# Layer norm in two parts at both joints of a macaron block, the deviation by ScalarE's square root, the last output weights split and folded on VectorE

### What does this kernel compute?

```python
def _layernorm(x, axis=-1, eps=1e-05):
    m = jnp.mean(x, axis=axis, keepdims=True)
    v = jnp.var(x, axis=axis, keepdims=True)
    return (x - m) / jnp.sqrt(v + eps)

# x: (4, 512, 128) float32. ffn: a mixture of experts in both projections of an attention layer
def _L0_ffn_ref(x, q_w, k_w, v_w, o_w, sel_v_w, sel_o_w, route_scale):   # H = 8 heads, E = 8 experts, top 2
    gate_v = _get_sel_gate(x, sel_v_w, rs)      # sigmoid, top 2 of 8, normalised, dense [B, S, H, E]
    gate_o = _get_sel_gate(x, sel_o_w, rs)
    q = jnp.einsum('bsd,hpd->bhsp', x, q_w.reshape(H, P, D))
    k = jnp.einsum('bsd,hpd->bhsp', x, k_w.reshape(H, P, D))
    xv = jnp.einsum('bsd,hedp->bshep', x, v_w.reshape(H, E, D, P))
    v = jnp.einsum('bshep,bshe->bhsp', xv, gate_v)
    att = jax.nn.softmax(jnp.einsum('bhqp,bhkp->bhqk', q, k) * SCALE, axis=-1)
    ctx = jnp.einsum('bhqk,bhkp->bqhp', att, v)
    weighted = ctx[:, :, :, None, :] * gate_o[..., None]
    return jnp.einsum('bshep,hepd->bsd', weighted, o_w.reshape(H, E, P, D))

x = L0_attn_x
x = x + 0.5 * _L0_ffn_ref(_layernorm(x), ...)
x = x + _L0_attn_ref(_layernorm(x), ...)        # 16 heads of 8
x = x + 0.5 * _L0_ffn_ref(_layernorm(x), ...)   # the same weights
return x
```

### What does the change do?

The four tiles' normalisation is cut into parts: tiles 0 to 2 and tile 3 at the first joint, tiles 0, 1 and tiles 2, 3 at the second. Each part has its own aggregation, square root, reciprocal, normalisation, transposes (with three spins between the parts) and copies. The inverse deviation is no longer GpSimd's power but ScalarE's square root with VectorE's reciprocal; ScalarE is made to load the table of the square root ahead and that of the exponential behind it. In the first layer head 7's output weights are split by VectorE in place of GpSimd, head 6's first folds go to VectorE as head 7's did, and one clearing of `alone` leaves slot 31 for the joint. The spins are 14 and 8 instead of 24 and 12 at the joints, 4 instead of 5 ahead of the stack, 36 instead of 40 ahead of the gates.

```diff
-BEFORE_NORM, BEFORE_STACK, BEFORE_ATTENTION, BEFORE_GATES = 24, 5, 8, 40
+BEFORE_NORM, BETWEEN_PARTS, BEFORE_STACK, BEFORE_ATTENTION, BEFORE_GATES = (14, 8), 3, 4, 8, 36
+NORM_PARTS = (((0, QT),), ((0, QT - 1), (QT - 1, QT)), ((0, QT // 2), (QT // 2, QT)))
+SPLIT_PARTS = (((0, QT),), ((0, QT - 1), (QT - 1, QT)), ((0, QT),))
+COPY_PARTS = (((0, QT),), ((0, QT),), ((0, QT // 2), (QT // 2, QT)))
+DVE_SPLIT_SLOTS = (QT * H, QT * H + 1)
+DVE_FOLDS = (H - 2, H - 1, 2 * H - 1)
-STACK_SLOTS, ALONE_SLOTS = (7, 11), (20, 25, 31)
+STACK_SLOTS, ALONE_SLOTS = (7, 11), (20, 25)
...
+            def prep_transpose(n, rings):
+                for i, (a, b) in enumerate(NORM_PARTS[n]):
+                    o = take("transposes", part_number(n, i), (rings[i],))
+                    if a > 0:
+                        for _ in range(BETWEEN_PARTS):
+                            mm(place("spin", spun[-1])[:], xhl[0][:, 0, 0:P], mh[:, 0, 0:4, :], start=True, stop=True)
+                    for k in range(a, b):
+                        pe.wait_ge(xn_ready, QT * n + k + 1)
+                        last = tr(o[:, k * P:(k + 1) * P], xn[:, k, :], ident[:])
+                    last.then_inc(xt_mm, 1)
...
+            def tables_for(function):
+                i = next(columns_left)
+                activation(tables[:, i:i + 1], eps[:], function)
+
+            def deviations(n):
+                for i, (a, b) in enumerate(NORM_PARTS[n]):
+                    act.wait_ge(mv_ready, through(NORM_PARTS, n - 1) + i + 1)
+                    activation(sd[:, a:b], mv[:, a:b, 1], ACT.Sqrt, bias=eps[:]).then_inc(sd_ready, 1)
...
+            tables_for(ACT.Sqrt)
+            deviations(1)
+            tables_for(ACT.Exp)
             prep(1)
...
-            def normalise(n):
-                dve.wait_ge(rstd_ready, n + 1)
-                for k in range(QT):
+            def invert(n, i):
+                a, b = NORM_PARTS[n][i]
+                dve.wait_ge(sd_ready, through(NORM_PARTS, n - 1) + i + 1)
+                own.link(v.reciprocal(rstd[:, a:b], sd[:, a:b]))
+
+            def normalise(n, i):
+                for k in range(*NORM_PARTS[n][i]):
                     v.tensor_scalar(xn[:, k, :], xs[:, k, :], mv[:, k, 0:1], rstd[:, k:k + 1],
                                     ALU.subtract, ALU.mult).then_inc(xn_ready, 1)
...
+            def split_last_outputs(half):
+
+                e = slice(half * G, (half + 1) * G)
+                dve.wait_ge(wo_lo, 2 * (H - 1))
+                dve.wait_ge(wo_hi, 2 * (H - 1) + half + 1)
+                v.tensor_tensor(wo[:, (H - 1) % 2, 1, e, :], rawo[:, (H - 1) % 2, e, :],
+                                wo[:, (H - 1) % 2, 0, e, :].bitcast(F32), ALU.subtract).then_inc(wo_lo, 1)
...
-                if j % H == H - 1:
+                if j in DVE_FOLDS:
                     own.link(last)
                     a = ot[:, u % 3, :]
                     last = v.tensor_tensor(a[:, 0:2 * D], a[:, 0:2 * D], a[:, 2 * D:4 * D], ALU.add)
...
-            for k in range(QT):
+            for k in range(QT - 1):
 
                 dve.wait_ge(o_fold, FULL - QT + k + 1)
                 last = tile_statistics(k)
             own.link(last)
-            aggregate()
-            normalise(1)
+            aggregate(*NORM_PARTS[1][0])
+            invert(1, 0)
+            dve.wait_ge(o_fold, FULL)
+            own.link(tile_statistics(QT - 1))
+            aggregate(*NORM_PARTS[1][1])
+            normalise(1, 0)
+            invert(1, 1)
+            normalise(1, 1)
             commit_x(1)
...
-            def rstd_(n):
-                pool.wait_ge(mv_ready, n + 1)
-                own.link(g_.tensor_tensor(ve[:], mv[:, :, 1], eps[:], ALU.add))
-                g_.tensor_tensor(rstd[:], ve[:], ph[:], ALU.pow).then_inc(rstd_ready, 1)
-
...
-                if 1 <= k < 3 and 1 <= g <= H:
+                if 1 <= k < 3 and 1 <= g < H:
                     split_outputs(g - 1, k - 1)
```

More of the change, by code:

```diff
@@ L65 @@
 HEADS_STEP = 8
-ALONE_ORDER = ((1, 0), (1, 1), (0, 1), (0, 0))
+ALONE_ORDER = ((1, 0), (1, 1), (0, 0), (0, 1))
 TILES_OF = ((0, 1), (2, 3))
@@ L81, in queries, with through, columns, part_number @@
     return S if j < H else OWN
+def through(parts, n):
+    return sum(len(p) for p in parts[:n + 1])
+def columns(part):
+    return slice(part[0] * P, part[1] * P)
+def part_number(n, i):
+    return through(NORM_PARTS, n - 1) + i
+def norm_of(part):
+    return next(n for n in range(len(NORM_PARTS)) if part < through(NORM_PARTS, n))
 def gate_tiles(f):
@@ L135, in macaron_kernel @@
         rsb = sb("rsb", [P, 2 * H])
-        ph = sb("ph", [P, QT])
-        eps = sb("eps", [P, QT])
+        eps = sb("eps", [P, 1])
         tick = sb("tick", [P, 1])
+        tables = sb("tables", [P, 6])
         xn = sb("xn", [P, QT, D])
@@ L144, in macaron_kernel @@
         mv = sb("mv", [P, QT, 2])
-        ve = sb("ve", [P, QT])
+        sd = sb("sd", [P, QT])
         rstd = sb("rstd", [P, QT])
@@ L219, in macaron_kernel @@
                              "wv_lo_first wo_hi wo_lo").split())
-        (mv_ready, rstd_ready, xn_ready, xt_mm, xt_ready, x_hi, prep_done, lg_mm, lg_exp, value_gates, output_weights) = (
-            sem(n) for n in ("mv_ready rstd_ready xn_ready xt_mm xt_ready x_hi prep_done lg_mm lg_exp value_gates "
+        (mv_ready, sd_ready, xn_ready, xt_mm, xt_ready, x_hi, prep_done, lg_mm, lg_exp, value_gates, output_weights) = (
+            sem(n) for n in ("mv_ready sd_ready xn_ready xt_mm xt_ready x_hi prep_done lg_mm lg_exp value_gates "
                              "output_weights").split())
@@ L362, in _ @@
             mm, tr = nc.tensor.matmul, nc.tensor.transpose
-            age = {}
+            age, spun = {}, []
             def take(what, i, ring):
@@ L380, in released @@
                 elif what == "transposes":
-                    pe.wait_ge(x_hi, i + 1)
-                    pe.wait_ge(xt_ready, i + 1)
+                    pe.wait_ge(x_hi, through(SPLIT_PARTS, norm_of(i)))
+                    pe.wait_ge(xt_ready, through(COPY_PARTS, norm_of(i)))
                 elif what == "logits":
@@ L432, in split3 @@
                 return mm(o, lo, rhi, start=False, stop=True)
-            def prep_transpose(n, ring):
-                o = take("transposes", n, ring)
-                for k in range(QT):
-                    pe.wait_ge(xn_ready, QT * n + k + 1)
-                    last = tr(o[:, k * P:(k + 1) * P], xn[:, k, :], ident[:])
-                last.then_inc(xt_mm, 1)
+            def prep_transpose(n, rings):
[8 more added lines that the diff above has]
+                    last.then_inc(xt_mm, 1)
             def prep_logits(f, ring):
                 o = take("logits", f, ring)
-                pe.wait_ge(xt_ready, 2 * f + 1)
                 for k in range(QT):
+                    if k == 0:
+                        pe.wait_ge(xt_ready, through(COPY_PARTS, 2 * f - 1) + 1)
+                    elif f == 1 and k == QT // 2:
+                        pe.wait_ge(xt_ready, through(COPY_PARTS, 2))
                     last = mm(o[:, k * P:(k + 1) * P], xT[:, k * P:(k + 1) * P], selT[:], start=True, stop=True)
@@ L452, in query @@
                 if j % H == 0:
-                    pe.wait_ge(prep_done, 2 * (j // H) + 1)
+                    pe.wait_ge(prep_done, through(SPLIT_PARTS, 2 * (j // H)))
                 h, n = j % H, queries(j)
@@ L556, in spin @@
                 o = take(what, i, ring)
+                spun.append(i)
                 for _ in range(n):
@@ L600, in stack @@
                     pe.wait_ge(stack_ready, 2)
-                    pe.wait_ge(prep_done, 2)
+                    pe.wait_ge(prep_done, through(SPLIT_PARTS, 1))
                 hi, lo = (wst[:, c, part].rearrange("p n r -> p (n r)")[:, g * P:(g + 1) * P] for part in range(2))
@@ L674, in project @@
                 last.then_inc(proj_mm, 1)
-            spin("spin", 0, (7,), BEFORE_NORM)
-            prep_transpose(1, (4,))
+            spin("spin", 0, (7,), BEFORE_NORM[0])
+            prep_transpose(1, (4, 3))
             spin("spin", 1, (7,), BEFORE_STACK)
@@ L702, in _ @@
                 project(i)
-            spin("spin", 3, (7,), BEFORE_NORM // 2)
-            prep_transpose(2, (4,))
+            spin("spin", 3, (7,), BEFORE_NORM[1])
+            prep_transpose(2, (4, 6))
             prep_logits(1, (5,))
@@ L730, in _ @@
             activation = nc.scalar.activation
+            columns_left = iter(range(6))
+            def tables_for(function):
[5 more added lines that the diff above has]
+                    activation(sd[:, a:b], mv[:, a:b, 1], ACT.Sqrt, bias=eps[:]).then_inc(sd_ready, 1)
             def prep(n):
-                act.wait_ge(xt_mm, n + 1)
-                o = place("transposes", n)
                 if n != 1:
-                    activation(xT[:], o[:], ACT.Copy).then_inc(xt_ready, 1)
-                    activation(xhl[n % 2][:, 0, :], o[:], ACT.Copy).then_inc(x_hi, 1)
-                else:
```

(77 more changed lines are left out.)

### What did one profiled run look like?

The page is one execution under the profiler, slowest core; times in us unless marked ns, Lnnn a source line. Parts: engine busy times, 40 slices in busy tenths (PEclk is TensorE's granted clock), DMA queues, the critical chain, the costliest instruction groups (busy, mean ns, idle before and its releaser), DMA issues.

```text
span 426.2 us, 8283 instructions; the slowest of 8 cores (422.8 to 426.2 us)
## 1 busy us (share of the span) xinstructions
PE 374.7 (88%) x1741; PEld 275.0 (65%) x1741; DVE 294.5 (69%) x832; ACT 281.1 (66%) x824; POOL 250.3 (59%) x423
## 2 busy tenths in 40 slices
PE   2678899999999999979789899877997999999963
PEld 1656677877878787757546444325876777877752
DVE  3797968788787877656378677313787877778753
ACT  2255888988989879744314666762066888788852
POOL 2234667899999998985355320001055677777763
PEclk9998999999999999998957999999999999999998
DMA  3990045371907097507021011000022055433120
GB/s 93 238 312 7 11 140 185 111 251 48 294 5 248 22 250 214 210 35 248 18 68 31 2 50 27 0 2 0 2 99 99 2 198 198 179 108 148 65 99 12
DMA packets 26433, 46.07 MB, mean 108 GB/s; under 512 B 1553, under 2 KB 21394, under 8 KB 22290
## 3 DMA queue, kind: packets, MB, share of 16 engines
q1 hardware_dynamic: 26386, 45.56, 33.6%
HBM read 26.81 MB, written 16.91 MB: 103 GB/s over the span
## 4 chain that ended last, share of the span: by engine, by line
PE 43%; POOL 23%; issue 12%; DVE 10%; ACT 8%; DMA 2%; POOLq 1%; SPq 1%; DVEq 0%; ACTq 0%
PE bank L430 8%; PE bank L432 7%; PE bank L431 7%; POOL ot L1358 4%; POOL vt L1334 4%; PE bank L624 3%; PE bank L639 3%; PE bank L651 3%; POOL wo L1328 3%; PE bank L487 3%; POOL ot L1359 3%; ACT vt L811 2%; POOL vv L1340 2%; POOL xs L1360 2%; DMA rawv<-in_L_ffn_v_w 2%
## 5 line engine op out<-in xcount | busy, mean ns | idle before, releaser
L1162 DVE SCALAR_TENSOR_TENSOR vt<-bank,gate,vt 128x128 f32<-128x128 f32 x256 | 71.9, 343 | 35.8 <-ACT vt L811 35.8
L811 ACT ACTIVATE vt<-bank,gate 128x128 f32<-128x128 f32 x256 | 73.5, 384 | 27.2 <-DVE gate L1077 12.7
L1334 POOL TENSOR_TENSOR vt<-vt 128x256 f32<-128x256 f32 x64 | 47.2, 738 | 54.8 <-DVE vt L1162 54.8
L845 ACT ACTIVATE ot<-bank,gn 128x128 f32<-128x128 f32 x192 | 55.2, 378 | 14.7 <-PE bank L432 12.7
L1176 DVE SCALAR_TENSOR_TENSOR ot<-bank,gn,ot 128x128 f32<-128x128 f32 x192 | 53.6, 342 | 14.6 <-ACT ot L845 14.6
L430 PE MATMUL bank<-wv,xhl 128*128 128x512 f32 x128 | 52.6, 411 | 5.9 <-POOL wv L1316 3.3
L432 PE MATMUL bank<-wv,xhl 128*128 128x512 f32 x128 | 51.7, 404 | 0.0
L431 PE MATMUL bank<-wv,xhl 128*128 128x512 f32 x128 | 51.6, 403 | 0.0
L1225 DVE TENSOR_REDUCE mmax<-bank 128x1 f32<-128x512 f32 x64 | 40.5, 685 | 14.9 <-PE bank L624 11.1
L1188 DVE TENSOR_TENSOR pt<-bank,pt 128x512 fp32r<-128x512 f32 x48 | 32.9, 686 | 17.7 <-ACT pt L833 17.7
L920 ACT ACTIVATE pm<-bank 128x512 f32<-128x512 f32 x64 | 35.0, 599 | 14.9 <-PE bank L639 14.5
(11 more groups left out here) (175 smaller groups left out, 838.7 us busy)
## 6 DMA issues: line engine op xcount, KB each, us to landing
wv_split<-wv SPq DMA_DIRECT2D x8, 1024.0 KB, 5.9
wo_split<-wo SPq DMA_DIRECT2D x8, 1024.0 KB, 8.1
wv<-wv_split SPq DMA_DIRECT2D x8, 1024.0 KB, 8.1
wo<-wo_split SPq DMA_DIRECT2D x8, 1024.0 KB, 5.8
rawv<-in_L_ffn_v_w SPq DMA_DIRECT2D x8, 512.0 KB, 7.5
rawo<-in_L_ffn_o_w SPq DMA_DIRECT2D x8, 512.0 KB, 9.4
alone<-qk SPq DMA_DIRECT2D x28, 64.0 KB, 2.0
qraw<-in_L_ffn_q_w SPq DMA_DIRECT2D x1, 512.0 KB, 6.1
```

The lines of the kernel that those rows point to most:

```text
L811: last = activation(vt[:, w % 2, e * P:(e + 1) * P], o[:, e * P:(e + 1) * P], ACT.Copy, scale=gate[:, f, k, h * E + e:h * E + e + 1])
L845: last = activation(ot[:, u % 3, e * D:(e + 1) * D], o[:, e * D:(e + 1) * D], ACT.Copy, scale=gn[:, j % 2, k, e:e + 1])
L1162: last = v.scalar_tensor_tensor(o, p[:, e * P:(e + 1) * P], gate[:, f, k, h * E + G + e:h * E + G + e + 1], o, ALU.mult, ALU.add)
L1334: own.link(g_.tensor_tensor(a[:, 0:2 * P], a[:, 0:2 * P], a[:, 2 * P:4 * P], ALU.add))
```

### How long did it take before?

| | |
|---|---|
| time, median of 3 | 428.14 us |
| the profiled execution's own time | 427.69 us |
| its span on the slowest core (cores 422.8 to 426.2) | 426.2 us |
| busy: TensorE, VectorE, ScalarE, GpSimd | 88%, 69%, 66%, 59% |
| chain that ended last: TensorE, GpSimd, issue, VectorE, ScalarE | 43%, 23%, 12%, 10%, 8% |

### Faster or slower?

Change in run time: -1.1%.

The kernel takes 423.62 us (median of 4 runs, 422.44 to 424.44) against 428.42 us before (4 runs): the ratio is 0.9887, 95% interval 0.9864 to 0.9909, so 4.8 us or 1.1% faster. The profiled execution took 422.44 us, its slowest core spans 420.6 us.

What follows compares the result with a forecast made beforehand. Three places, each on the path to the end, were taken to bound the gain: the first layer's end and both joints. 2.1 + 1.3 + 1.9 + 1.0 = 6.3 us saved gives 421.9 us, 8 in 10 between 419.0 and 425.2.

Steps and rivals of the forecast that it cites:

- The four steps of the sum: End of first layer (wait, then clock), first joint, second joint: 2.1 + 1.3 + 1.9 + 1.0 = 6.3 us saved.
- The wait for GpSimd: End of first feed-forward layer: with VectorE splitting head 7's weights, TensorE starts 1.7 to 2.4 us earlier, taken as 2.1.
- The clock behind the wait: Head 7's products, first layer: without the idle the clock should hold, VectorE's 1.57 us a tile sets the rate; 1.3 us saved.
- The first joint: Last sum in xs to first stack product: three tiles normalised early, only one tile's work follows the last; 1.9 us saved.
- shorter spins as the way to a slower kernel: TensorE idles before its next work, attention's clock falls 0.92 to 0.84, VectorE's work cancels first gain: 431.8 us; slower 0.04.
- ScalarE's second table load: First joint: the second table load takes back a little of the saving, within the 1.9 us counted.
- The second joint: Early root saves about 0.9 us, three spins and table reload cost some, four fewer spins before gates help; 1.0 us in all.
- The early root: Second joint: saves about 0.9 us of the 1.63 us VectorE idles for GpSimd's power.
- The four spins fewer ahead of the gates: Second joint, before the gates: said to help, no size of its own, within the 1.0 us in all.

### Why the prediction held, and where it missed

The main cause of the gain is the end of the first layer. Before, TensorE stood idle for 2.6 us until GpSimd, behind its folds, had split the last output weights, and its next products ran at half clock (0.63 us each instead of 0.40). With this part of the change alone the kernel took 425.53 us against 428.85 us before, 3.3 us faster, with the wait gone; with this part taken out of the changed kernel and all the rest kept, the wait was back and the kernel took 426.45 us, so that the rest alone gave 2.4 us.

The whole change gave 4.8 us where 6.3 were forecast (428.14 less 6.3 is 421.84, stated as 421.9). The time lies within the forecast range because of its width and of some luck. The four steps of the sum gave 1.93 + 1.16 + 0.47 + 1.19 = 4.75 us in the profiled executions. What the sum left out came close to nothing by chance: 0.73 us gained by the end of the first layer, 0.94 given back at three later marks.

- **The wait for GpSimd, 2.1 us forecast.** Right. VectorE's splits and folds delayed head 7's context by 0.36 us (0.7 at most was forecast), the wait gave back 2.29: 1.93 us net.
- **The clock behind the wait, 1.3 us forecast.** Right: with the idle time gone the last products kept full clock in all eight cores, and 1.16 us came from it (1.43 us with the end of the first layer changed alone, 7.80 to 6.37 us from the first to the last product).
- **The first joint, 1.9 us forecast.** This is the step that failed: 0.47 us came. The forecast took three tiles as normalised early, so that only the fourth tile's normalisation and shorter transposes, copies and splits would follow the last addition. The diff already shows otherwise: in the program's order of VectorE's work `normalise(1, 0)`, the three tiles, stands behind the fourth tile's statistics and aggregation, and those wait for the last addition. Nor was VectorE free much earlier: it is busy with the last tile's weighing and fold until 194.76 us, and the three tiles' inverse deviation is ready at 196.43, after the last addition (195.97). So all four tiles are normalised behind it, the three from 197.11 to 198.11. What came was a shorter way to the first normalisation, 1.14 us instead of 2.49 in all eight cores. Behind it nothing got shorter: to the first product of the stack 3.37 us pass where the clock held, 3.20 before. So the joint saves 1.2 us when nothing else goes wrong (5.69 to 4.5). Of that, half the cores lost 1.1 again: the 14 spins end 2.1 us before the first transpose, TensorE fell to half clock, and the spins between the parts held up the fourth tile's transpose. The forecast named shorter spins as the way to a slower kernel, but put the harm into the attention and none into its own sum. With 22 spins instead of 14, and nothing else, the stretch took 4.51 us in all eight cores and the kernel 422.01 us against 428.85 before.
- **ScalarE's second table load, "a little" forecast.** Right: with the load moved behind the copies the stretch from the last addition to the first stack product shrank from 4.51 to 4.37 us where the clock held, 0.14 us, and the kernel's time did not change beyond its noise. The load itself took 1.28 us. The Trainium skill, page "ScalarE: Activation LUTs", section "What ACT_TABLE_LOAD costs", gives about 1283 ns for the load and about 1380 ns of drain on top; the trace agrees with the first and shows no such drain here: the root ended at 197.58 us, the load ran from 197.60 to 198.88, the next instruction began at 198.89. Most of it is hidden, since VectorE normalises and TensorE transposes meanwhile. The same page ("Table sets: the hidden batching unit") says that copies are in every table; the trace agrees: with the load moved behind the copies, ScalarE copied with the root's table loaded and no load between.
- **The second joint, 1.0 us forecast.** Right in size: 1.19 us between the marks' medians, and core by core 17.45 us instead of 18.74 in the median from the first residual addition to the gates. All of it lies ahead of the first normalisation, which starts 2.89 us behind the start of that addition instead of 4.16 in all eight cores; from there to the gates 14.56 us pass, 14.58 before. The early root was put at 0.9 us, so this step gave more than its size, and what stands behind it gave nothing. The four spins fewer ahead of the gates did not help either: from the gates to the first transposed probabilities 8.79 us pass, 8.68 before.
- **Root or parts.** No run changes one of the two alone. The first normalisation of the kernel, which has the root but no parts, starts 0.79 us behind its aggregation instead of 1.63. By that the root gives an estimated 0.84 us of the 1.35 and 1.27 us that the two joints save ahead of the first normalisation, and the parts some 0.5 and 0.4.
- **The first normalisation, left out of the sum.** The square root there lets it start 0.84 us sooner in all eight cores. How much of that lasts to the end of the first layer is not shown. Head 7's reciprocals stand at 178.80 us against 179.53 before (median of the cores). But in three other runs with this root the mark stands at 178.94, 179.15 and 180.07 us, and with the end of the first layer changed alone, which has no root there, at 179.31: the same early code scatters by more than the 0.73.
- **Given back later.** The attention took 0.31 us more in the median: in four of eight cores it took 83.5 to 83.7 us, in the others 82.0 to 82.1, as in seven of eight cores before (82.0 to 82.2). They differ by the clock: the four longer ones were granted 0.88 or 0.89 over the attention, the others 0.92. Two of the four had kept full clock at the first joint and two had not, so the one fall does not simply bring the other; what does is open. The second layer took 0.45 us more. Of that, 0.38 lie between its first gates and the next ones, 17.63 us instead of 17.25 in the median; this comes with the joints' part, as with the end of the first layer changed alone it is 17.25 again. Which edit of the joints costs it is open.

### What carries over to other kernels?

Where a slow engine makes the last operand of a stage, look for the wait it causes at the stage's end: moving two 1.3 us splits off a queue that was 91% busy there onto one that was 60% busy paid twice, by the wait and by the clock that the wait had cost. Before counting on work that is done early, see in the program where it stands in its engine's order, and in the trace whether that engine is free early: here the three tiles' normalisation stood behind the last tile's statistics, and VectorE was busy until just before that tile came, so nothing behind the first normalisation got shorter. When a chain gets shorter or its start moves, size the filler of TensorE anew by the idle time that the trace shows ahead of the next real product: eight spins more ahead of the first joint were worth 1.9 us.

### What was not expected of the hardware?

The same idle time does not always cost the clock. In one execution of the changed kernel TensorE was idle for 2.11 us on core 0 and 2.16 us on core 1, on the same code; core 0 kept a granted clock of 1.00 from 197 to 203 us, core 1 got 0.72 (a part of it at 1.2 of 2.4 GHz). It split the eight cores four to four, and the kernel's time is that of the slowest core. In the changed kernel with the end of the first layer put back as it was, 1.58 to 1.60 us of idle time at the same place cost four cores the clock, and 1.59 to 1.95 us did not cost it the other four. At the end of the first layer of the kernel before, one core of eight waited 2.68 us behind the context's split, as long as the others, and still took only 6.56 us for the products that took the others 7.8 to 8.0. The Trainium skill, page "TensorE: Matmul & The Clock Gate", Part 1, says of a kernel's start that the number of products at the lower clock varies from run to run; the trace shows such a variation in the middle of a kernel as well. So one core's trace does not tell whether a wait costs the clock; all eight do.
